# An audio tower layer: the shared network's last product in eleven matmuls over 128-row pieces

## What was changed

The 448 hidden rows are cut as 128, 128, 128 and 64. The low part of the last 64 rows is written under the high part, on partitions 64 to 127 of the same tile, and w2's last 64 rows are held twice, on both halves of the partitions. So one 128-row matmul gives high x high and low x high of the tail, and a 64-row matmul gives its product with w2's low part. The matmuls become eleven: two high x high in the step of the transpose, both ahead of attend(0), and nine in the next step. The one between attend(0) and the router's matmuls goes. The copies of the hidden transpose become two instructions each on ScalarE and VectorE.

```diff
-        w2s = resident("w2s", [HW, HC, D])
+        w2s = resident("w2s", [P, HC, D])
...
-                    load(raw_2[:, :, :], sw2.rearrange("(k p) h -> p k h", p=HW))
+                    load(raw_2[:, 0:3, :], sw2[0:3 * P, :].rearrange("(k p) h -> p k h", p=P))
+                    for q in range(2):
+                        load(raw_2[q * (P // 2):(q + 1) * (P // 2), 3, :], sw2[3 * P:HID, :])
...
+        TAIL = HID - 3 * P
...
-                        return nc.tensor.matmul(ps[0:C, 6, :], hT[c][0:HW, k, 0:C], w2s[part][0:HW, k, 0:D],
+                        return nc.tensor.matmul(ps[0:C, 6, :], hT[c][:, k, 0:C], w2s[part][:, k, 0:D],
                                                 start=(k == 0 and part == 0 and c == 0), stop=last)
+                    def down_tail():
+                        return nc.tensor.matmul(ps[0:C, 6, :], hT[0][0:TAIL, 3, 0:C], w2s[1][0:TAIL, 3, 0:D],
+                                                start=False, stop=False)
+                    def down_both(last=False):
+                        return nc.tensor.matmul(ps[0:C, 6, :], hT[0][:, 3, 0:C], w2s[0][:, 3, 0:D],
+                                                start=False, stop=last)
+                    def turn_hidden():
+                        for k in range(3):
+                            nc.tensor.transpose(ps[:, 4, k * C:(k + 1) * C], gb[0:C, k * P:(k + 1) * P],
+                                                ident[0:C, 0:C])
+                        last = nc.tensor.transpose(ps[0:TAIL, 4, 3 * C:4 * C], gb[0:C, 3 * P:HID], ident[0:C, 0:C])
+                        return last
...
                     if has(3):
-                        down_part(3, 0)
+                        down_part(2, 0)
                         down_part(0, 1)
...
                     if has(3):
-                        for k in range(1, HC):
+                        for k in range(1, 3):
                             down_part(k, 1)
+                        down_tail()
                     if has(0):
                         scores(3)
...
-                        for k in range(HC):
-                            last = down_part(k, 0, c=1, last=(k == HC - 1))
-                        last.then_inc(dn_ps.sem, 1)
+                        for k in range(3):
+                            down_part(k, 0, c=1)
+                        down_both(last=True).then_inc(dn_ps.sem, 1)
...
-                        turn(4, HW, gb).then_inc(hT_ps.sem, 1)
+                        turn_hidden().then_inc(hT_ps.sem, 1)
...
                     if has(1):
                         attend(0)
                     if has(2):
-                        down_part(2, 0)
-
                         pe.wait_ge(m16_sb.sem, m16_sb.at(f))
                         pe.wait_ge(hT_lo.sem, hT_lo.at(f))
...
-                        hi_part(hT, 4, HW).then_inc(hT_hi.sem, 1)
+                        nc.scalar.activation(hT[0][:, 0:3, 0:C], ps[:, 4, 0:3 * C].rearrange("p (k c) -> p k c", k=3),
+                                             ACT.Copy)
+                        nc.scalar.activation(hT[0][0:TAIL, 3, 0:C], ps[0:TAIL, 4, 3 * C:4 * C],
+                                             ACT.Copy).then_inc(hT_hi.sem, 1)
...
-                        lo_part(hT, 4, HW).then_inc(hT_lo.sem, 1)
+                        nc.vector.tensor_tensor(hT[1][:, 0:3, 0:C],
+                                                ps[:, 4, 0:3 * C].rearrange("p (k c) -> p k c", k=3),
+                                                hT[0][:, 0:3, 0:C].bitcast(F32), ALU.subtract)
+                        nc.vector.tensor_tensor(hT[0][TAIL:P, 3, 0:C], ps[0:TAIL, 4, 3 * C:4 * C],
+                                                hT[0][0:TAIL, 3, 0:C].bitcast(F32),
+                                                ALU.subtract).then_inc(hT_lo.sem, 1)
```

More of the change, by code:

```diff
@@ L154, in audio_tower @@
             raw_3 = sbuf("raw_3", [P, KC, HID], F32, c0)
-            raw_2 = sbuf("raw_2", [HW, HC, D], F32, c0)
+            raw_2 = sbuf("raw_2", [P, HC, D], F32, c0)
             trif = sbuf("trif", [P, P], F32, c0)
@@ L158, in audio_tower @@
             n_loads = [0]
-            N_LOADS = NH + 11
+            N_LOADS = NH + 13
             jobs = [(raw_q[:, j, :], wqkv, P * j) for j in range(KC)]
@@ L291, in audio_tower @@
         hT = parts("hT", [P, HC, P])
+        TAIL = HID - 3 * P
+        assert 2 * TAIL == P
         h3 = pair("h3", [P, D])
```

## What the kernel has to compute

```python
# x: (128 batches, 375, 512); per batch q, k, v are (125, 512)
weight = softmax(einsum('bct,bcs->bts', q * scale, k * scale))
h = einsum('bts,bcs->bct', weight, v)                    # (128, 125, 512)
h = h + attention(layernorm(h))                          # 8 heads, 2 kv heads, softcap, Wo
xf = layernorm(h)
scores = softmax(xf @ gate_w)                            # 8 experts, top 2
out = silu(xf @ sw1) * (xf @ sw3) @ sw2                  # shared network, HID = 448, sw2: (448, 512)
out = out.at[token_idx].add(routed_out)                  # routed experts
h = h + out
```

## Where the time went without the edit

| what | value |
| --- | --- |
| median of 3 runs | 6585.67 us (6573.56 to 6594.48) |
| profiled execution, its own time | 6559.67 us |
| its span | 6557.9 us |
| mean granted TensorE clock | 0.978 of full speed |
| TensorE matmul busy | 6148.8 us, 94% |
| VectorE busy | 3898.8 us, 59% |
| ScalarE busy | 2779.8 us, 42% |
| GpSimd busy | 2607.8 us, 40% |
| 500 to 3600 us: ScalarE idle before tanh (`capped`), waiting for TensorE | 29.7 us, 108 times |
| 500 to 3600 us: TensorE idle before the scores (L433), waiting for ScalarE's exp | 51.8 us, 108 times |

### Its profile

How to read it: one execution, slowest core, us unless ns; L and a number is a source line. 1 busy time by engine, 2 the same in 40 slices (tenths; PEclk the granted TensorE clock), 3 DMA queues, 4 the chain that set the end, 5 groups by cost and what they waited for, 6 DMA issues and landing times. The chain is left out here.

```text
span 6557.9 us, 108185 instructions
## 1 busy us (share of the span) xinstructions
PE 6148.8 (94%) x32968; PEld 5183.9 (79%) x32968; DVE 3898.8 (59%) x9600; ACT 2779.8 (42%) x5184; POOL 2607.8 (40%) x1865
## 2 busy tenths in 40 slices
PE   5999999999999999999999969999999999999999
PEld 4888888888888888888888757777778777777788
DVE  4777777777777777777777733334333333333333
ACT  3444444444444444444444423333333333333333
POOL 1333333333333333333333235445455555454454
PEclk8999999999999999999999989999999999999999
DMA  2111111111111111111111144455455445454531
GB/s 68 46 47 44 42 47 46 42 46 47 42 44 47 44 42 46 47 41 45 47 43 43 34 111 121 119 127 127 118 121 121 124 124 125 121 132 121 127 99 45
DMA packets 273408, 495.62 MB, mean 76 GB/s; under 512 B 39444, under 2 KB 112148, under 8 KB 273236
## 3 DMA queue, kind: packets, MB, share of 16 engines
q1 hardware_dynamic: 202452, 363.37, 18.7%
q0 software_dynamic: 70912, 131.71, 10.4%
HBM read 370.13 MB, written 140.28 MB: 78 GB/s over the span
## 5 line engine op out<-in xcount | busy, mean ns | idle before, releaser
L1305 POOL DMA_INDIRECT out_dram<-res,entries x280 | 522.1, 1865 | 1248.9 <-DVE res L1246 933.4
L1180 ACT ACTIVATE scaled<-rows,entries 128x512 f32<-128x512 f32 x280 | 202.2, 722 | 1059.6 <-DMA rows<-normed_rows,entries 1059.0
L619 ACT ACTIVATE e<-ps,shift 128x512 f32<-128x512 f32 x512 | 347.4, 684 | 670.9 <-DVE shift L718 635.1
L1104 PE MATMUL ps<-e_hi,rT_hi 128*128 128x448 f32 x2240 | 619.3, 400 | 10.6 <-POOL e_lo L1284 10.6
L1284 POOL TENSOR_TENSOR e_lo<-raw,e_hi 128x1792 fp32r<-128x1792 f32 x140 | 570.3, 4074 | 16.4 <-ACT e_hi L1173 13.4
L1246 DVE COPY res<-ps 128x512 f32<-128x512 f32 x280 | 193.6, 692 | 628.5 <-PE ps L1104 590.0
L1104 PE MATMUL ps<-e_lo,rT_hi 128*128 128x448 f32 x2240 | 566.6, 376 | 0.0
L1104 PE MATMUL ps<-e_hi,rT_lo 128*128 128x448 f32 x2240 | 564.7, 375 | 0.0
L904 POOL TENSOR_SCALAR ve<-ag 125x1 f32<-125x1 f32 x256 | 56.7, 222 | 1124.7 <-DVE ag L734 1085.7
L1104 PEld LDWEIGHTS ps<-e_lo,rT_hi 128*128 128x128 f32 x2240 | 441.0, 197 | 36.4
L1104 PEld LDWEIGHTS ps<-e_hi,rT_lo 128*128 128x128 f32 x2240 | 437.0, 195 | 36.9
(11 more groups left out here) (201 smaller groups left out, 15633.6 us busy)
## 6 DMA issues: line engine op xcount, KB each, us to landing
raw<-in_L_ffn_w SPq DMA_DIRECT2D x210, 896.0 KB, 5.7
X<-in_x SPq DMA_DIRECT2D x128, 750.0 KB
normed_rows<-y SPq DMA_DIRECT2D x128, 250.0 KB
out_dram<-h SPq DMA_DIRECT2D x128, 250.0 KB
rows<-normed_rows,entries POOLq DMA_INDIRECT x280, 4.7
out_dram<-res,entries POOLq DMA_INDIRECT x280
routed_entries<-entry,slot POOLq DMA_INDIRECT x256
raw<-in_L_ffn_sw SPq DMA_DIRECT2D x3, 896.0 KB
```

Of the source, the lines that this page charges most:

```text
L619: nc.scalar.activation(e[:, i, :], ps[:, (i + 1) % 2, :], ACT.Exp, scale=QS, bias=shift[:, i:i + 1], accum_out=total[:, i:i + 1]).then_inc ...
L1104: ins = nc.tensor.matmul(dst, lhs[a][:rows_, k, :], rhs[b][:rows_, k, 0:width], start=(k == 0 and i == 0), stop=(k == KC - 1 and i == 2))
L1180: nc.scalar.activation(scaled[i % 2][:], rows[i % 2][:], ACT.Copy, scale=entries[group[1] % 2][:, i, 1:2]).then_inc(scaled_sb.sem, 1)
L1305: nc.gpsimd.indirect_dma_start(out, bass.IndirectOffsetOnAxis(ap=entries[group[1] % 2][:, i, 0:1].bitcast(I32), axis=0), res[i % 2][:], No ...
```

## On the chip

Slower: a run takes 0.57% more time than it did.

The changed kernel took 6622.97 us in the median of 6 runs (6603.21 to 6632.77), the kernel before 6586.88 us (6 runs). The ratio is 1.0057, 95% interval 1.0035 to 1.0079: slower by 23 to 52 us. The median lies beyond 6614 us, the upper end of the forecast range.

The account below looks back on a forecast made before the run. TensorE was taken to bound the tower; -4 us for the removed matmul and +13 us for the handover gave +9 us, perhaps a little less, so 6592 us was forecast, range 6568 to 6614 us.

Parts of the forecast that it names:

- The removed matmul stands ahead of the second value product: Between the attention's two value products: the matmul fills time waited for probabilities anyway; of its 0.22 us only slack is won.
- The gain was put at 4 us: At the second value product's weight load: slack of 0.05 and 0.11 us less about 0.05 us for the semaphore, 4 us in all.
- A handover between row sizes costs 0.1 us: Around the 64-row tail product: next start after 0.33 us, not 0.22; at least one handover, perhaps two, 13 us up to 26 us.
- a partly hidden handover: At the tail product: the sum of +9 us perhaps a little less, with the second handover free and the first partly hidden.
- The way named as the strongest to a slower kernel: At tail and probabilities: both handovers cost 0.1 us, nothing is won; 6585.67 + 26 = 6612 us.
- The split copies on ScalarE and VectorE fall under slack: At the hidden transpose: second instructions lie under slack; ScalarE's extra copy fits into 0.27 us of idle time before the tanh.
- Little behind the tail product absorbs its cost: Behind the 64-row tail product in each batch: little there absorbs the handover cost, put at 13 us, up to 26 us.

## Looking back

### Why the prediction was wrong

The main cause: the new 64-row product for the last 64 hidden rows stands between 128-row products, and at the change to 64 rows and at the change back TensorE's next weight load did not run under the matmul before it (the load path stood idle 0.37 and 0.24 us). Going in and out cost 0.39 us per batch (1.78 us where 1.39 us had been, between the same two landmarks), 50 us over 128 batches. The removed matmul paid nothing towards it, because it had filled a wait. With that product widened to 128 rows, and all else of the change kept, the kernel took 1.0009 times the time of the one before (0.9994 to 1.0023) instead of 1.0057 (1.0035 to 1.0079); with a single matmul of the kernel before narrowed to 64 rows it took 1.0093 (1.0058 to 1.0128).

Point by point:

- The removed matmul stands ahead of the second value product, whose probabilities are not ready, so hardly anything is won: this step was right. The gain was put at 4 us, from distances of 0.05 and 0.11 us between the end of the probabilities and the next weight load, less 0.05 us for the semaphore; the 0.05 us had no row that shows it as the whole of that path. The rest was no slack: the weight load comes 0.083 us in the mean behind the probabilities in the kernel before and 0.082 us in the changed one, where TensorE has nothing else to do. And in the kernel with eleven matmuls and the tail product widened to 128 rows the tower ended 1.05 us later, so none of the 4 us came. The matmul's 0.23 us became a wait of 0.24 us per batch for ScalarE's probabilities (25.3 us in 106 batches, before 0.2 us). The counter-test, eleven matmuls with the tail product on 128 rows, the wait filled as before and one matmul less between the last two groups of token-mixing scores, made the kernel faster: 6543.68 us beside 6567.89 us, 0.9967 (0.9950 to 0.9984).
- A handover between row sizes costs 0.1 us, and the tail makes one for sure and perhaps a second, 13 us in the sum: this step failed, in size and in number. Both handovers are paid and they cost 0.39 us together, not 0.1 us. The 0.1 us came from one distance in the trace of before, from the last 64-row scores product to the first product behind it, 0.33 us instead of 0.22 us. That is only half of one handover. The first product behind it starts together with its own uncovered weight load, and the second one is late too: in the kernel before that next distance is 0.34 us (mean of 107 batches) instead of 0.23 us, hidden in a row that joins the products. So the trace of before already held the price: 0.1 + 0.1 = 0.2 us for one handover, 0.4 us for two. In the changed kernel it is 0.33 us to the tail product, 0.41 us from it to the first scores product and 0.34 us to the second, where each is 0.23 us otherwise. The whole price is read between landmarks on both sides, not from one pair of starts.
- The forecast, 6592 us, was 6 us above the kernel before, while the sum -4 + 13 gives 9 us; the 3 us taken off for a partly hidden handover had no row, and the timelines show nothing of the handovers hidden.
- The way named as the strongest to a slower kernel, both handovers paid at 0.1 us and nothing won, 6612 us, was what happened, with a price per handover of about half of the true one. Slower by over 0.3% had been given a chance of 0.22, no change one of 0.65. Measured was 6623 us, 36 us above the kernel before by the medians; 50 us by the timelines is within the interval of the ratio (23 to 52 us).
- The split copies on ScalarE and VectorE fall under slack: right. With them in place and the tail on 128 rows the tower's end moved by 1.05 us.
- Little behind the tail product absorbs its cost: right. In the means over the batches between 500 and 3600 us a batch takes 29.13 us instead of 28.74 us, the 0.39 us in full, and outside the stretch with the tail TensorE's landmarks stay within 0.04 us of their places, but for the router's two small products, which stand 0.29 us earlier in the place of the removed matmul.

The Trainium skill, page "TensorEngine Tiling (Array Packing)", section "Key Properties", says that a change of the tiling mode, not merely of the tile, drains TensorE; its section "Available Configurations" lists shapes of 64 rows and of 128 rows apart. If the lone 64-row product is such a change, it makes two drains, one in and one out. The runs agree with that, with 0.39 us for the pair, and with the same 0.39 us when two 64-row products stand side by side; that it is the array that drains, no run here shows by itself.

### What to carry to other kernels

A lone matmul with 64 rows in a stream of 128-row products was no cheaper than one with 128 rows but cost 0.39 us more here: pad it, or let the spare rows carry something harmless, such as the low x low term here. Before counting a removed instruction as a gain, look at what the next one waits for, and take it out where the next one waits for nothing; even there ScalarE took back a quarter of the gain here. Price a change of the row size over a stretch with landmarks on both sides of it, since half of the cost sits behind the first instruction in the new size.

### What the runs showed of the hardware

I had not expected the size. With matmuls of 512 columns that start 0.23 us apart and a granted clock of 1.00 in the tower (full speed, 2.4 GHz), one excursion to 64 rows took 0.39 us, as much as 1.7 matmuls; it did not depend on whether one or two 64-row products were in it (1.79 us both times), nor on 112 or 128 rows around it (1.79 and 1.78 us). Products of 112, 125 and 128 rows follow one another with no such gap: in the kernel before a 125-row product at 2014.37, the first of three with 112 rows at 2014.60, a 125-row one again at 2015.29, and from 125 to 128 rows 2015.76 and 2015.99. A second point was not expected either: the first weight load of a 64-row product began only 0.33 us after the start of the last 128-row matmul (2008.45 to 2008.77), whereas one step before, the load for the second 128-row product began at the same moment as the matmul ahead of it (2008.21 for both). The kernel's own 64-row scores show a third: their two products, on partitions 0 to 63 and 64 to 127, start 0.01 us apart, and a pair of them takes one step of 0.22 us. Paired so, 64 rows do the work of two products in one step; a lone one between longer ones does not.
